# Attention phase: maxima over pairs of banks, one output bank a head, values in batches of eight units, split of the maxima on GpSimd

**Trace summary.** One profiled execution on the slowest core, in us unless ns is written; L12 is line 12 of the kernel. 1 busy time (PEld: TensorE's weight loads), 2 busy tenths in 40 slices (PEclk: granted clock), 3 DMA queues, 4 the chain that ended last, 5 costly groups with the idle time before them and its releaser, 6 DMA issues. The chain is left out here.

```text
span 1530.6 us, 26187 instructions
## 1 busy us (share of the span) xinstructions
PE 1292.7 (84%) x7318; PEld 664.3 (43%) x7318; DVE 1010.0 (66%) x2059; ACT 734.7 (48%) x1376; POOL 180.6 (12%) x201
## 2 busy tenths in 40 slices
PE   2695895995885388889999999999999999999953
PEld 1583683783773177752333323333233332333332
DVE  4235335325334555567898878988799897998956
ACT  1331431421421111107777777777677776777710
POOL 0201201211211533320000000000000000000023
PEclk9796895885885688888999999999899999999976
DMA  5400100100100400001111011110011011110100
GB/s 104 57 2 0 49 0 0 49 0 0 49 0 0 48 4 0 0 1 16 18 18 13 6 18 18 17 14 5 18 17 17 8 11 18 17 17 6 13 4 28
DMA packets 74569, 26.12 MB, mean 17 GB/s; under 512 B 62067, under 2 KB 73763, under 8 KB 74454
## 3 DMA queue, kind: packets, MB, share of 16 engines
q1 hardware_dynamic: 74454, 24.75, 11.1%
HBM read 19.92 MB, written 4.81 MB: 16 GB/s over the span
## 5 line engine op out<-in xcount | busy, mean ns | idle before, releaser
L1088 DVE TENSOR_REDUCE mxp<-ps 128x1 f32<-128x512 f32 x1048 | 663.1, 681 | 98.8 <-PE ps L970 94.7
L1071 ACT ACTIVATE prob<-ps 128x512 f32<-128x512 f32 x1024 | 534.4, 602 | 198.9 <-PE ps L980 198.8
L970 PE MATMUL ps<-kb,qb 72*128 72x512 bf16 x1048 | 408.5, 390 | 9.9 <-issue 5.8
L980 PE MATMUL ps<-qb,kb 75*128 75x512 bf16 x1027 | 395.2, 385 | 3.0 <-ACT prob L1071 3.0
L1015 PE MATMUL ps<-prob,vh 128*32 128x512 f32 x2048 | 277.0, 613 | 0.0
L970 PEld LDWEIGHTS ps<-kb,qb 72*128 72x128 bf16 x1048 | 102.4, 98 | 349.2 <-DVE mxp L1088 229.6
L980 PEld LDWEIGHTS ps<-qb,kb 75*128 75x128 bf16 x1027 | 101.3, 99 | 83.1 <-ACT prob L1071 10.4
L695 ACT COPY lv<-ps 128x512 f32<-128x512 f32 x96 | 55.9, 585 | 96.4 <-PE ps L359 96.4
L1015 PEld LDWEIGHTS ps<-prob,vh 128*32 128x32 f32 x2048 | 40.5, 108 | 107.9 <-issue 101.1
L542 DVE TENSOR_TENSOR xs<-ps,xs 128x256 f32<-128x256 f32 x96 | 40.1, 423 | 65.3 <-PE ps L359 65.1
L1172 POOL COPY vh<-v_all 128x128 f32 x16 | 4.7, 293 | 589.8 <-PE ps L1015 574.3
(11 more groups left out here) (270 smaller groups left out, 1265.2 us busy)
## 6 DMA issues: line engine op xcount, KB each, us to landing
qb<-qk_parts SPq DMA_DIRECT2D x162, 32.0 KB
kb<-qk_parts SPq DMA_DIRECT2D x162, 32.0 KB
qk_parts<-qkparts SPq DMA_DIRECT2D x16, 192.0 KB, 2.8
bias<-rel_table SPq DMA_DIRECT2D x16, 120.0 KB
w1e<-in_ffn_w SPq DMA_DIRECT2D x8, 176.0 KB, 2.9
w3e<-in_ffn_w SPq DMA_DIRECT2D x8, 176.0 KB, 3.0
w2e<-in_ffn_w SPq DMA_DIRECT2D x8, 128.0 KB, 2.8
out<-out_res SPq DMA_DIRECT2D x4, 256.0 KB, 2.5
```

The source lines that it names most:

```text
L970: return mm(ps[:, MB + slot % MR, :], qb[buf][0:ROWS, f * P:(f + 1) * P], kb[buf][0:ROWS, blk * 512:(blk + 1) * 512], start=True, stop=True)
L980: return mm(ps[:, EB + (j * NU + u) % ER, :], kb[j][0:KR, kt * P:(kt + 1) * P], qb[j][0:KR, q0:q0 + 512], start=True, stop=True)
L1071: nc.scalar.activation(prob[:, u // QUAD % RING, u % QUAD, :], ps[:, EB + (j * NU + u) % ER, :], ACT.Exp).then_inc(*act_s.ends(f"e{j}.{u}"))
L1088: return v.tensor_reduce(mxp[:, h % 2, f, blk:blk + 1], ps[:, MB + slot % MR, :], AX.X, ALU.max)
```

**Timings so far.**

| what | before |
|---|---|
| profiled execution, span of the profile | 1530.6 us |
| median of three timed runs | 1534.56 us |
| PE, DVE, ACT, POOL busy, share of the span | 84%, 66%, 48%, 12% |
| attention phase, window 753 to 806 us: PE, DVE, ACT busy | 53.00, 47.38, 38.78 of 53.00 us, granted clock 1.00 |
| window 860 to 960 us: PE, DVE, ACT busy | 97.56, 85.65, 71.26 of 100 us, granted clock 0.98 |
| GpSimd copy L1172, once a head, window 900 to 1400 us | waited 383.9 us in 8 waits |
| transposes of the output L986, window 900 to 1400 us | 84, mean 286 ns |

**Reference program.**

```python
D_HIDDEN, NB_HEADS = 128, 16            # d_head = 8; one batch of 2,048 tokens
q = x @ Wq.T + bq; k = x @ Wk.T + bk; v = x @ Wv.T + bv
att = jnp.einsum('nqd,nkd->nqk', qm, km)            # 16 heads of 2048 x 2048
att = jax.nn.softmax(att, axis=-1)
att_out = jnp.einsum('nqk,nkd->nqd', att + batch_pos, vm)
att_out = att_out.reshape(d_batch, q_len, d) @ Wo.T + bo
```

**Change tried.** A step `s` now holds two units. Two searches fill a pair of banks, and one VectorE instruction takes the maximum over the 1,024 elements of both. The banks are now three for exponentials, two pairs for searches and one for outputs. The turned maxima and the turned output borrow a search pair in their turn. The values of eight units are multiplied together, after four steps. The loop over queries is innermost, so that a column group is a block of 512 queries and one bank holds a whole head; the output is fetched, turned and divided once a head and the sum over two accumulators (L1108) is gone. The four instructions that split the maxima into three bf16 parts run on GpSimd. The diff, cut to its core:

```diff
-    NU = NC * QB
-    NV = NU // QUAD
-    ER = 3
-    MR = 3
-    EB, MB, OB = 0, ER, ER + MR
-    AHEAD = 24
-    LAST = NU - 1 - AHEAD
-    TURN = LAST + MR + 1
+    NS = NC * QB // 2
+    NU = 2 * NS
+    BATCH = 2
+    NV = NU // (QUAD * BATCH)
+    SLOTS, ER = 2, 3
+    MB, EB, OB = 0, 2 * SLOTS, 2 * SLOTS + ER
+    AHEAD = 12
+    LAST = NS - 1 - AHEAD
+    TURN = LAST + 2
     RING = 4
-    FETCH = (NU // 2 + 2, 2)
+    FETCH, TURN_OUT = 3, 3
...
         def search(buf, t, slot):
-            f, blk = tile_block(t)
-            return mm(ps[:, MB + slot % MR, :], qb[buf][0:ROWS, f * P:(f + 1) * P],
-                      kb[buf][0:ROWS, blk * 512:(blk + 1) * 512], start=True, stop=True)
+            f, half = divmod(t, 2)
+            for i in range(2):
+                blk = 2 * half + i
+                ins = mm(ps[:, MB + 2 * slot + i, :], qb[buf][0:ROWS, f * P:(f + 1) * P],
+                         kb[buf][0:ROWS, blk * 512:(blk + 1) * 512], start=True, stop=True)
+            return ins
...
+                def slot_free(use):
+                    k = USES.index(use)
+                    pe.wait_ge(dve_s.sem, dve_s.now(USES[k - SLOTS], m) if k >= SLOTS else dve_s.before(USES[k - SLOTS], m))
+
                 def values(v):
-                    for n in range(QUAD):
-                        kt = (QUAD * v + n) % (NU // 2) // 2
-                        ins = mm(ps[32 * n:32 * n + VW, OB + half, :], vh[:, j, kt, :], prob[:, v % RING, n, :],
-                                 start=(v % (NV // 2) == 0), stop=(v % (NV // 2) == NV // 2 - 1))
+                    for kt in range(v * BATCH, (v + 1) * BATCH):
+                        for q in range(QB):
+                            ins = mm(ps[32 * q:32 * q + VW, OB, :], vh[:, j, kt, :], prob[:, kt % RING, q, :],
+                                     start=(kt == 0), stop=(kt == NC - 1))
                     ins.then_inc(*pe_s.ends(f"av{j}.{v}"))
...
+                for s in SR:
+                    h, t = item(j, s)
...
+                    slot_free(f"mx{j}.{s}")
+                    search(h % HPT, t, slot_of(f"mx{j}.{s}")).then_inc(*pe_s.ends(f"mx{j}.{s}"))
+                    if s == TURN:
+                        slot_free(f"nmT{j}")
+                        turn_maxima(slot_of(f"nmT{j}")).then_inc(*pe_s.ends(f"mT{j}"))
+                    if s == TURN_OUT:
+                        slot_free(f"o{j}")
+                        pe.wait_ge(act_s.sem, act_s.now(f"oc{j}", m))
+                        turn_output(slot_of(f"o{j}")).then_inc(*pe_s.ends(f"oT{j}"))
+                    for i in range(2):
+                        n = 2 * s + i + ER
...
+                        pe.wait_ge(act_s.sem, act_s.now(f"e{hb}.{ub}", m))
+                        scores((j + n // NU) % HPT, n % NU).then_inc(*pe_s.ends(f"st{j}.{n}"))
+                    if s % 4 == 3:
+                        values(s // 4)
...
         def largest(h, t, slot):
-            f, blk = tile_block(t)
-            return v.tensor_reduce(mxp[:, h % 2, f, blk:blk + 1], ps[:, MB + slot % MR, :], AX.X, ALU.max)
+            f, half = divmod(t, 2)
+            return v.tensor_reduce(mxp[:, h % 2, f, half:half + 1], ps[:, MB + 2 * slot:MB + 2 * slot + 2, :].rearrange("p b t -> p (b t)"), AX.X, ALU.max)
...
-                ins = v.tensor_reduce(osum[:, half, 4 * q:4 * q + 4, :], acc[:, q, :, 0:DH + 1, :], AX.X, ALU.add)
...
+        def sums(slot):
+            return v.reciprocal(rec[:], turned(slot)[:, :, :, DH])
...
     @block.gpsimd
+        split = [lambda: p_.tensor_copy(nms[:, 0, :], nmT[:]),
+                 lambda: p_.tensor_tensor(nmr[:], nmT[:], nms[:, 0, :], ALU.subtract),
+                 lambda: p_.tensor_copy(nms[:, 1, :], nmr[:]),
+                 lambda: p_.tensor_tensor(nms[:, 2, :], nmr[:], nms[:, 1, :], ALU.subtract)]
```

More of the change, by code:

```diff
@@ L830, in attention_phase @@
 def attention_phase(nc, ctx, sb, sem, ps, c, keep):
-    NU = NC * QB
-    HT = NC // 2
-    QUAD = 4
-    NV = NU // QUAD
-    ER = 3
-    MR = 3
-    EB, MB, OB = 0, ER, ER + MR
-    AHEAD = 24
-    LAST = NU - 1 - AHEAD
-    TURN = LAST + MR + 1
+    NS = NC * QB // 2
+    NU = 2 * NS
+    QUAD = QB
+    BATCH = 2
[5 more added lines that the diff above has]
+    TURN = LAST + 2
     RING = 4
-    FETCH = (NU // 2 + 2, 2)
+    FETCH, TURN_OUT = 3, 3
     NTURN = NT // HPT
@@ L866, in attention_phase @@
     nmr = sb("nmr", [NC, P], F32)
-    rec = sb("rec", [P, 2, HT], F32)
-    oq = sb("oq", [P, 2, 512], F32)
-    osum = sb("osum", [P, 2, HT, DH + 1], F32)
+    rec = sb("rec", [P, QB, QB], F32)
+    oq = sb("oq", [P, 512], F32)
     max_loaded = [sem(f"max_loaded{j}") for j in range(HPT)]
     max_stored, held = sem("max_stored"), sem("held")
[L873 to L881, removed]
@@ L883, in slot_before, with item, slot_uses, slot_of @@
-    def slot_before(j, u, ring):
+    JR, SR, UR = range(HPT), range(NS), range(NU)
+    def item(j, s):
+        return (j + 1, s + AHEAD) if s <= LAST else (j + 2, s - LAST - 1)
+    def slot_uses(j):
+        uses = []
+        for s in SR:
+            uses.append(f"mx{j}.{s}")
+            uses += [f"nmT{j}"] * (s == TURN) + [f"o{j}"] * (s == TURN_OUT)
+        return uses
+    USES = sum((slot_uses(j) for j in JR), [])
+    assert len(USES) % SLOTS == 0
+    def slot_of(use):
+        return USES.index(use) % SLOTS
@@ L885, in slot_before, with unit_before @@
+    def unit_before(j, u):
         here = j * NU + u
[L886 to L889, removed]
+        last = here - ER
+        if here < ER:
+            last = HPT * NU - 1 - (HPT * NU - 1 - here) % ER
+        return divmod(last, NU), here < ER
     def pe_names(j):
         names = []
[L893 to L900, removed]
@@ L901, in pe_names @@
-        return names
-    def output_names(j, half):
-        return [f"{n}{j}{half}" for n in ("sum", "rec", "o")]
+        for s in SR:
+            names.append(f"mx{j}.{s}")
+            names += [f"mT{j}"] * (s == TURN) + [f"oT{j}"] * (s == TURN_OUT)
+            names += [f"st{j}.{2*s+i+ER}" for i in range(2)]
+            names += [f"av{j}.{s//4}"] * (s % 4 == 3)
+        return names
     def dve_names(j):
         names = []
[L908 to L916, removed]
+        for s in SR:
+            names.append(f"mx{j}.{s}")
+            names += [f"nmx{j}"] * (s == LAST) + [f"nmT{j}"] * (s == TURN) + [f"rec{j}", f"o{j}"] * (s == TURN_OUT)
@@ L922, in act_names @@
             names.append(f"e{j}.{u}")
-            names += [f"oc{j}{half}" for half in range(2) if u == FETCH[half]]
+            names += [f"oc{j}"] * (u == FETCH)
         return names
@@ L928, in attention_phase @@
     act_s = Steps(sem("act_b"), sum((act_names(j) for j in JR), []))
-    pool_s = Steps(sem("pool_b"), [f"vh{j}" for j in JR])
-    first = dict(pe=sem("first_pe"), dve=sem("first_dve"))
+    pool_s = Steps(sem("pool_b"), sum(([f"vh{j}"] + [f"m{k}{j}" for k in range(4)] for j in JR), []))
+    first = dict(pe=sem("first_pe"), dve=sem("first_dve"), pool=sem("first_pool"))
     last = dict(pe=sem("last_pe"), dve=sem("last_dve"), act=sem("last_act"))
@@ L949, in _ @@
     def _(sp):
-        sp.wait_ge(first["dve"], 6)
+        sp.wait_ge(first["pool"], 4)
         load_maxima(sp, 0, 16)
@@ L956, in _ @@
                 load_head(sp, keep, m * HPT + (j + 2), (j + 2) % HPT)
-                sp.wait_ge(dve_s.sem, at(dve_s, "m3", m, j))
+                sp.wait_ge(pool_s.sem, pool_s.now(f"m3{j}", m))
                 load_maxima(sp, (j + 1) % HPT, m * (16 * HPT) + 16 * (j + 2))
@@ L968, in search, with turn_maxima, turn_output @@
         def search(buf, t, slot):
-            f, blk = tile_block(t)
-            return mm(ps[:, MB + slot % MR, :], qb[buf][0:ROWS, f * P:(f + 1) * P],
-                      kb[buf][0:ROWS, blk * 512:(blk + 1) * 512], start=True, stop=True)
-        def turn_maxima():
-            return nc.tensor.transpose(ps[0:NC, OB, 0:P], nmx[:], c["ident"][:])
+            f, half = divmod(t, 2)
[4 more added lines that the diff above has]
+            return ins
+        def turn_maxima(slot):
+            return nc.tensor.transpose(ps[0:NC, MB + 2 * slot, 0:P], nmx[:], c["ident"][:])
         def scores(j, u):
-            half, kt, q = u // (NU // 2), u % (NU // 2) // 2, u % 2
-            q0 = half * HT * P + q * 512
-            return mm(ps[:, EB + (j * NU + u) % ER, :], kb[j][0:KR, kt * P:(kt + 1) * P], qb[j][0:KR, q0:q0 + 512],
+            kt, q = divmod(u, QB)
+            return mm(ps[:, EB + (j * NU + u) % ER, :], kb[j][0:KR, kt * P:(kt + 1) * P], qb[j][0:KR, q * 512:(q + 1) * 512],
                       start=True, stop=True)
-        def turn_output(half):
+        def turn_output(slot):
             for t in range(4):
-                ins = nc.tensor.transpose(ps[:, OB + half, t * P:(t + 1) * P], oq[:, half, t * P:(t + 1) * P], c["ident"][:])
+                ins = nc.tensor.transpose(ps[:, MB + 2 * slot, t * P:(t + 1) * P], oq[:, t * P:(t + 1) * P], c["ident"][:])
```

(153 more changed lines are left out.)

**Effect.** Run time went up by 2.4%.

The kernel with the change took 1571.28 us (median of four runs, 1565.40 to 1574.17), the kernel before beside it 1534.01 us: a ratio of 1.0241, 95% interval 1.0217 to 1.0265. It is slower, by 37 us. The profiled execution has a span of 1567.6 us, 37.0 us over the one before; the granted clock, averaged over the span, is 0.882 against 0.885. The clock has a small part in the difference: another run of the changed kernel also had 0.885, and its span of 1563.6 us is 33.0 us over the one before.

The account below looks back on a forecast made before the run. TensorE was taken to bound the attention phase. Blocks add 2.5 us a head, turnings gain 0.5: 2.0 us a head, 32 us in 16 heads; forecast 1564 us, range 1535 to 1592.

Parts of the forecast that it names:

- TensorE bounds the phase: Attention phase: TensorE was put as the limit, four units repeating every 2.85 us; VectorE's work was not the limit.
- 0.05 us as a wait for VectorE: In four units of the kernel before, only 0.05 us of the 2.85 us was read as TensorE waiting for VectorE.
- eight units would take 0.3 us more: Block of eight units: ends at 6.0 us, 0.3 us more than before, with third and fourth search pairs starting late.
- the time from VectorE's end to the next search: Between VectorE finishing and TensorE's next search: put at 0.21 us.
- The batch of eight: Values of eight units in one batch on TensorE: 1.00 plus some 0.85 us, and one transition less.
- a maximum over a pair would take 1.21 us: VectorE's maximum over a pair: put at 1.21 us, from 682 ns over 512 elements; the next 1.13 us later.
- turning outputs and maxima, with half as many transposes: Per head: four transposes less gain about 0.9 us, borrowed slots bring waits; together 0.5 us gained.
- the 2.4 us taken as its cost before: Turning outputs and maxima before: 48.0 us between GpSimd copies against 45.6 us of units, so 2.4 us a head.
- the split on GpSimd is off the path: Splitting the maxima on GpSimd: off the path, since nine steps pass before its result is needed.
- The sum of 2.0 us a head: Whole change: 2.0 us a head slower, 32 us in 16 heads; slower was given 0.78.
- The way to a faster kernel: VectorE frees pairs in time or TensorE makes up waits: blocks 5.4 us, kernel some 1490 us; over 0.3% faster 0.15.

**Why the prediction was right, and where two of its terms were not.**

The main cause of the slowdown is the longer batch of values. With the change in full the kernel took 1571.28 us, 2.4% more than the 1534.01 us before; with batches of four units put back and everything else of the change kept it took 1537.91 us beside 1535.96 us for the kernel before, a ratio of 1.0020 (0.9996 to 1.0043). During a batch of eight TensorE makes no scores for 1.85 us, VectorE runs dry (idle 1.26 us in each block), and then TensorE has to hold its third and fourth pair of searches 0.19 and 0.26 us for VectorE to free a slot. These 0.45 us are more than the 0.24 us that one batch fewer saves. With the batches of four back, the same work takes 5.66 us instead of 5.88, 1.8 us less a head, some 28 us in 16 heads.

The batch does not act alone. Put by itself into the kernel before, with its three single search slots, the batch of eight cost 11 us (1547.02 us): there the waits for VectorE covered the 1.46 us that turning outputs and maxima costs a head. With the full change they do not cover it, and turning costs 2.1 us a head; it costs as much with the batches of four, so these 0.7 us belong to the rest of the change.

- That TensorE bounds the phase, and that less work on VectorE brings nothing by itself: right. In a normal block of the kernel before TensorE does not wait at all; the prediction read 0.05 us as a wait for VectorE, because a weight load carries VectorE's name as its releaser, but the matmul behind it started at the usual distance of 0.22 us. With pairs and short batches VectorE is relieved and the kernel is not faster.
- That eight units would take 0.3 us more, 6.0 instead of 5.70 us, through waits before the third and fourth pair: right in mechanism. The two waits are where they were put, 0.19 and 0.26 us long where 0.33 and 0.27 had been forecast; the block takes 5.88 us. The mis-sized term is the time from VectorE's end to the next search. The forecast took it as 0.21 us from the kernel before, where TensorE did not wait and the rest was its own rhythm; where it does wait it is 0.06 us (912.92 to 912.98). The batch of eight, estimated at 1.85 us, took 1.85.
- That a maximum over a pair would take 1.21 us: right, it took 1.218. The forecast added 0.53 us to the 0.682 us of 512 elements, and no row of the kernel before shows that step; it measured 0.54. The Trainium skill, VectorE: DVE Perf Modes, in the section on the TRN2 errata, gives a VectorE instruction that reads PSUM 120 cycles plus one per element (where no perf mode divides them) at 0.96 GHz. By that page an estimate for 1,024 elements is 1.19 us and for 512 it is 0.66; the traces show 2 to 4% more.
- That turning outputs and maxima, with half as many transposes, would gain 0.5 us a head: wrong. It went from 1.46 to 2.13 us, a loss of 0.7 us. Two steps failed. First, the 2.4 us taken as its cost before held the longer fourth heads of the loop: the 48.0 us read as the time of a head is the mean wait of the GpSimd copy over eight heads, two of them long, while an ordinary head takes 47.0 us. Second, four transposes cost 0.43 us, not 0.9, so dropping four of them won little, while TensorE now waits 0.83 us around the turned output, most of it for a search slot that VectorE is still reading.
- That the split on GpSimd is off the path: right. The block that needs its result lasts 5.88 us like the others.
- The sum of 2.0 us a head, 32 us in all: 2.17 us and 37 us. The blocks were put 1.0 us a head too long and the turnings 1.2 us too short, so the nearness of the sum is in part luck. The 1564 us stated is not quite that sum either: 1534.56 + 32 is 1567 us.
- The way to a faster kernel, blocks of 5.4 us if VectorE freed the pairs in time: it did not come about even then. With maxima over three quarters of the elements VectorE was in time, and the block took 5.65 us, since the scores then waited for ScalarE's three banks. The Trainium skill, Perfetto Trace Analysis, Optimization Strategy, says that a gap which repeats on the engine that should be saturated can mean too little SBUF or PSUM for the next tile. The trace agrees: the two waits recur in every block, and behind them stand two search slots. The same two slots were enough with batches of four, so the number of slots is too small only for the long batch.

**What to carry to other kernels.**

When one engine feeds others through a few buffers, the length of its uninterrupted other work has to be paid from these buffers: compare it with what is queued behind, and then replay the catching up, instruction by instruction, not the shares of busy time. A fixed cost saved per batch (0.24 us here) is worth having only while no buffer runs out. A buffer borrowed for something rare costs the wait for its last reader, so borrow it where that reader has long been done, not right after filling it.

**What the runs showed of the hardware.**

- A weight load whose idle time is put down to another engine need not have been held by it. In the kernel before the load named VectorE, and the matmul behind it kept its rhythm. The distance between starts of matmuls tells; when VectorE did hold it, load and matmul followed its end by 0.05 and 0.06 us.
- Four transposes of 128 x 128 float32 in the kernel before cost TensorE 0.43 us, 0.11 us each, though the profile gives one a mean of 286 ns; their records overlap.
- A second batch of four float32 value matmuls right behind the first costs 0.85 us, the first 1.00 us; the entry costs 0.09 us.
- The granted clock can fall without a long pause of TensorE. In the changed kernel it was 0.50 (1.2 GHz) from 1232.2 to 1238.4 us; matmuls started every 0.43 us and a batch of eight units took 3.57 us. In the 5.7 us up to 1231.7 us the clock was 1.00, and TensorE's only pauses there were two waits, of 0.45 and 0.42 us.
- Where TensorE waited for VectorE all through a block, extra work on TensorE was free: the old kernel with long batches spent 0.2 us a head on turning outputs and maxima that cost 1.46 us before.
